# The last tile of a recommendation kernel: a quarter of its layer products on GpSimd, and the last chunk's second tower layer with samples on partitions

**Trace summary.** The page is one execution under the profiler, slowest core; times in us unless marked ns, Lnnn a source line. Parts: engine busy times, 40 slices in busy tenths (PEclk is TensorE's granted clock), DMA queues, the critical chain, the costliest instruction groups (busy, mean ns, idle before and its releaser), DMA issues.

```text
span 590.9 us, 11123 instructions
## 1 busy us (share of the span) xinstructions
PE 507.7 (86%) x4120; PEld 232.3 (39%) x4120; DVE 554.8 (94%) x300; ACT 496.5 (84%) x1482; POOL 450.6 (76%) x305
## 2 busy tenths in 40 slices
PE   1699788888878898989989898998989899898975
PEld 1344343333334443344434344443444344343434
DVE  1799999999999999989999999999999999999974
ACT  1353989898998999797999989899998989999884
POOL 6776978889797988879797888979798887917100
PEclk9999999999999999999999999999999999999997
DMA  3633032130303122130303113030312213010000
GB/s 93 162 90 90 11 108 64 52 92 21 105 19 99 45 72 74 41 102 11 108 28 90 54 56 89 27 108 10 99 46 67 77 37 108 2 36 2 1 1 0
DMA packets 16081, 35.43 MB, mean 60 GB/s; under 512 B 7254, under 2 KB 7643, under 8 KB 16028
## 3 DMA queue, kind: packets, MB, share of 16 engines
q0 software_dynamic: 12288, 33.57, 19.7%
q1 hardware_dynamic: 3740, 1.15, 0.9%
HBM read 34.70 MB, written 0.01 MB: 59 GB/s over the span
## 4 chain that ended last, share of the span: by engine, by line
PE 32%; POOL 25%; DVE 23%; issue 11%; ACT 7%; DMA 1%; DVEq 0%; POOLq 0%; ACTq 0%
DVE prods L285 14%; POOL gathered L230 13%; PE ps L591 12%; POOL inner L218 12%; DVE zprods L304 8%; PE ps L566 6%; PE ps L690 5%; PE ps L634 4%; ACT zprods L430 3%; PE ps L621 3%; PE ps L677 2%; ACT xt L378 1%; ACT zprods L445 1%; DVE zprods L336 1%; ACT zprods L532 1%
## 5 line engine op out<-in xcount | busy, mean ns | idle before, releaser
L285 DVE TENSOR_TENSOR prods<-ps,xt 128x2048 f32<-128x2048 f32 x192 | 428.0, 2279 | 9.6 <-ACT xt L378 7.5
L230 POOL DMA_INDIRECT gathered<-in_tbl,idx x256 | 245.6, 959 | 78.3 <-issue 73.2
L430 ACT ACTIVATE zprods<-zprods,bias_sb 128x256 f32<-128x256 f32 x480 | 238.5, 510 | 0.0
L591 PE MATMUL ps<-prods,w_sb 128*32 128x512 f32 x1536 | 207.6, 607 | 23.1 <-DVE prods L285 23.0
L218 POOL TENSOR_TENSOR inner<-xt 128x3072 f32<-128x3072 f32 (+2 forms) x45 | 204.8, 4586 | 19.9 <-ACT xt L378 19.5
L566 PE MATMUL ps<-ident,gathered 128*128 128x128 f32 x512 | 84.9, 292 | 39.8 <-DVE prods L285 21.8
L304 DVE TENSOR_TENSOR zprods<-ps,u_sb 128x2048 f32<-128x2048 f32 (+1 forms) x60 | 112.7, 1878 | 2.0 <-ACT zt L439 2.0
L378 ACT ACTIVATE xt<-ps 128x512 f32<-128x512 f32 x128 | 75.7, 591 | 36.2 <-PE ps L566 36.2
L566 PEld LDWEIGHTS ps<-ident,gathered 128*128 128x128 f32 x512 | 57.8, 148 | 113.0 <-issue 101.8
L430 ACT ACTIVATION_READ_ACCUMULATOR zprods<-zprods,bias_sb 128x1 f32 x480 | 97.2, 203 | 0.0
L634 PEld LDWEIGHTS ps<-pick_sb,relus 128*128 128x128 f32 x544 | 66.8, 191 | 52.9 <-ACT relus L401 30.7
(11 more groups left out here) (33 smaller groups left out, 170.6 us busy)
## 6 DMA issues: line engine op xcount, KB each, us to landing
gathered<-in_tbl,idx POOLq DMA_INDIRECT x256
wt<-in_w_top SPq DMA_DIRECT2D x1, 512.0 KB, 4.3
idx<-in_ids SPq DMA_DIRECT2D x1, 128.0 KB, 2.1
zt<-in_dense SPq DMA_DIRECT2D x1, 128.0 KB, 3.3
wt<-in_w_top SPq DMA_DIRECT2D x1, 128.0 KB, 3.9
ident<-in_identity SPq DMA_DIRECT2D x1, 64.0 KB, 1.9
w_sb<-in_w SPq DMA_DIRECT2D x1, 64.0 KB, 1.9
out_y<-y SPq DMA_DIRECT2D x3, 1.5 KB
```

Of the source, the lines that this page charges most:

```text
L230: pool.indirect_dma_start(out=gathered[:, t % 2, f, :], out_offset=None, in_=tables[f], in_offset=bass.IndirectOffsetOnAxis(ap=idx[:, F * ...
L285: nc.vector.tensor_tensor(piece(prods[:, (NP * t + n) % RING, :]), over_f(x_bank(g, c)[:, :]), over_g(columns(t, f, c)), ALU.mult).then_in ...
L430: last = nc.scalar.activation(z, z, ACT.Relu, bias=bias12_sb[:, o:o + 1], accum_out=zt[:, s, O + o:O + o + 1])
L591: last = nc.tensor.matmul(ps_pairs[ROWS * q:ROWS * (q + 1), :], w0_sb[:, part, c, :], prods[:, (NP * t + n) % RING, BANK * q:BANK * (q + 1 ...
```

**Starting point.**

| what | value |
|---|---|
| time, median of 3 runs (lowest to highest) | 592.64 us (591.34 to 592.83) |
| the profiled execution: its own time, its span | 592.71 us, 590.9 us |
| busy share of PE, DVE, ACT, POOL | 86%, 94%, 84%, 76% |
| granted TensorE clock, mean of the span | 0.994 |
| granted clock from 581.60 to 584.30 us, and from 584.30 to 589.20 us | 0.59, 0.53 |
| last sum of layer 1, of layer 2 on VectorE ends | 573.70 us, 581.38 us |
| the last store: issued, end of the span | 589.43 us, 590.9 us |
| a load of 128 x 1 values on the same queue, issue to landing | 2.0 us |
| a 128x1024 product on VectorE, mean of one (last tile) | 1.22 us |
| a sum on VectorE, a sum on ScalarE (start to start) | 0.41 us, 0.49 us |

**Reference program.**

```python
e = jnp.stack([tbl_0[ids[:, 0]], ..., tbl_15[ids[:, 15]]], axis=1)      # x: [2048, 16, 256], f32
...
xk = x
for i in range(3):                                                       # Ws: [3, 16, 256], bs: [3, 16]
    z = jnp.einsum('bfe,bge->bfge', x, xk).reshape(B_, F_ * F_, E_)
    z = jnp.swapaxes(z, 1, 2)
    z = jnp.einsum('bcl,oc->bol', z, Ws[i]) + bs[i][None, :, None]
    z = jax.nn.relu(z)
    z = jnp.sum(z, axis=-1)                                              # [2048, 16]
    outs.append(z)
    xk = jnp.broadcast_to(z[:, :, None], (B_, F_, E_))
z = jnp.concatenate(outs, axis=1)                                        # [2048, 48]
h = jnp.concatenate([z, dense_ctx], axis=1)                              # [2048, 64]
h = jnp.maximum(h @ W_top1 + b_top1, 0.0)                                # 64 -> 512
h = jnp.maximum(h @ W_top2 + b_top2, 0.0)                                # 512 -> 256
y = h @ W_top3                                                           # 256 -> 1
```

**Patch.** Seven things change, all of them in or around the last tile. GpSimd makes outputs 12 to 15 of each layer's products of tile 15, VectorE the other three quarters; VectorE first copies layer 1's `z` to SBUF for it. VectorE makes sums 7 to 15 of layer 1 and 8 to 15 of layer 2 (before: 8 to 15 and 9 to 15). Tile 14's last half layer product goes behind the last pair product of tile 15 instead of ahead of it. The last three of tile 14's sums go from ScalarE to VectorE. For layer 2 VectorE reads `u` of tile 15 from PSUM, where TensorE transposes it a second time. In the last chunk the second tower layer has `h1` as weights and 256 columns of `W_top2`, the bias enters as a matmul with one row of ones, and one VectorE instruction clips, multiplies with `W_top3` and sums. The result is then one value on each of 128 partitions, and the last store writes it from there.

```diff
 LAYER_AFTER = (2, 3, 8, 10)
+LAYER_AFTER_LAST = (2, 3, 8, 11)
+SHARED = 5
-SCALAR_SUMS = (8, 9)
+SCALAR_SUMS = (7, 8)
...
+        w_row, weighted = squares[:, 0, 0:H2], squares[:, 1, 0:H2]
+        b_row, ones = squares[0:1, 0, H2:2 * H2], squares[0:1, 0, 2 * H2:2 * H2 + P]
...
+        def last_product(engine, layer, q, u):
+            z = ps_z[LAST % 2][:, 0:O] if layer == 0 and engine is nc.vector else zt[:, LAST, O * layer:O * (layer + 1)]
+            outputs = slice(QUARTER * q, QUARTER * (q + 1))
+            return engine.tensor_tensor(zprods[:, layer, outputs, :, :],
+                                        z.unsqueeze(1).unsqueeze(3).to_broadcast([P, QUARTER, F, F]),
+                                        u[:, outputs, :].unsqueeze(2).to_broadcast([P, QUARTER, F, F]), ALU.mult)
...
+            for layer in range(L - 1):                                    (GpSimd)
+                if layer == 0:
+                    pool.wait_ge(u_ready, NB)
+                    pool.wait_ge(z0_kept, 1)
+                else:
+                    pool.wait_ge(scalar_summed, 1)
+                    pool.wait_ge(vector_summed, 2)
+                pool.wait_ge(zsummed, NZ * (LAST - 1) + 2 * layer + 2)
+                last_product(nc.gpsimd, layer, 3, u_sb[:, LAST % 2, layer, :, :]).then_inc(pool_ready, 1)
...
+            sp.wait_ge(y_ready, 1)
+            sp.dma_start(out[LAST, :].unsqueeze(1), y_last[:]).then_inc(stored, 16)
...
             def last_sums(layer):
-                dve.wait_ge(last_ready, 4 * (layer + 1))
+                dve.wait_ge(last_ready, 3 * (layer + 1))
                 for o in range(SCALAR_SUMS[layer], O):
+                    if o == 3 * QUARTER:
+                        dve.wait_ge(pool_ready, layer + 1)
+                    last = add_bias_clip_sum(LAST, layer, o)
...
+            dve.wait_ge(zprods_ready, NZ * LAST)
+            dve.wait_ge(zscaled, LAST)
+            for o in range(HALF + SHARED, O):
+                last = add_bias_clip_sum(LAST - 1, 1, o)
+            last.then_inc(vector_summed, 1)
             for layer in range(L - 1):
-                for q in range(4):
-                    last_product(layer, q)
+                if layer == 0:
...
+                    nc.vector.tensor_copy(zt[:, LAST, 0:O], ps_z[LAST % 2][:, 0:O]).then_inc(z0_kept, 1)
...
+                for q in range(3):
+                    dve.wait_ge(zsummed, NZ * (LAST - 1) + 2 * layer + q // 2 + 1)
+                    u = ps_z[(LAST - 1) % 2][:, :].rearrange("p (f l o) -> p l o f", f=F, l=L - 1)[:, layer, :, :]
+                    last_product(nc.vector, layer, q, u if layer else u_sb[:, LAST % 2, layer, :, :]).then_inc(
+                        last_ready, 1)
                 last_sums(layer)
-            for j in (2, 4, 6):
+            for j in (2, 4):
                 last_top(j)
+            dve.wait_ge(top_done, NJOBS * (NCHUNK - 1) + 6)
+            nc.vector.scalar_tensor_tensor(weighted, ps_z[LAST % 2][:, 0:H2], zero[:, 0:1], w_row, ALU.max,
+                                           ALU.mult, accum_out=y_last[:]).then_inc(y_ready, 1)
...
-            for j in (0, 1, 3, 5, 7):                                     (ScalarE)
+            for j in (0, 1, 3):
                 top(NCHUNK - 1, j)
...
+            def last_top():                                               (TensorE)
+                n = NCHUNK - 1
+                into = ps_z[LAST % 2][:, 0:H2]
...
+                nc.tensor.matmul(into, ones, b_row, start=True, stop=False)
+                for j in range(5):
+                    top(n, j)
+                for c in range(4):
...
+                    last = nc.tensor.matmul(into, h1[:, c, 0:P], wt2[:, c, :], start=False, stop=(c == 3))
+                last.then_inc(top_done, 1)
...
-            for n in (NCHUNK - 2, NCHUNK - 1):
-                for j in range(NJOBS):
-                    top(n, j)
+            pe.wait_ge(zprods_ready, NZ * LAST)
+            for i in range(FB):
+                last = nc.tensor.transpose(ps_z[(LAST - 1) % 2][:, P * i:P * (i + 1)], u_all[:, P * i:P * (i + 1)],
+                                           ident[:])
+            last.then_inc(u_turned, 1)
+            for j in range(NJOBS):
+                top(NCHUNK - 2, j)
+            last_top()
```

More of the change, by code:

```diff
@@ L107, in tower @@
 def tower(nc, tables, ids, dense, w0, wu, bias0, bias12, identity, pick0, w_top1, w_top2, w_top3, b_top1, b_top2,
-          out):
+          b_row2, w_row3, out):
     f32, i32, u32 = mybir.dt.float32, mybir.dt.int32, mybir.dt.uint32
@@ L148, in tower @@
         zero = sb("zero", [P, 1])
+        y_last = sb("y_last", [P, 1])
+        w_row, weighted = squares[:, 0, 0:H2], squares[:, 1, 0:H2]
+        b_row, ones = squares[0:1, 0, H2:2 * H2], squares[0:1, 0, 2 * H2:2 * H2 + P]
         ps = [ctx.enter_context(nc.psum_tensor(f"ps{i}", [P, BANK], f32)) for i in range(8)]
@@ L156, in tower @@
         top_loaded = sem("top_loaded")
+        last_loaded = sem("last_loaded")
         rows_loaded = [[sem(f"rows_loaded{r}{k}") for k in range(NK)] for r in range(2)]
@@ L179, in tower @@
         zero_set = sem("zero_set")
+        z0_kept = sem("z0_kept")
         last_ready = sem("last_ready")
+        pool_ready = sem("pool_ready")
         scalar_summed = sem("scalar_summed")
@@ L183, in tower @@
         vector_top = sem("vector_top")
+        y_ready = sem("y_ready")
         top_done = sem("top_done")
@@ L251, in _ @@
                     gather(t + 1, block_order(t + 1)[ahead:])
+            for layer in range(L - 1):
+                if layer == 0:
[6 more added lines that the diff above has]
+                last_product(nc.gpsimd, layer, 3, u_sb[:, LAST % 2, layer, :, :]).then_inc(pool_ready, 1)
         @block.sync
@@ L268, in store @@
                 first, tiles = CHUNKS[n]
-                sp.wait_ge(top_ready, NJOBS * (n + 1) - (3 if n == NCHUNK - 1 else 0))
+                sp.wait_ge(top_ready, NJOBS * (n + 1))
                 sp.dma_start(out[first:first + tiles, :].rearrange("a p -> (a p)").unsqueeze(0),
                              y[:, 0:P * tiles]).then_inc(stored, 16)
-            for n in range(NCHUNK):
+            for n in range(NCHUNK - 1):
+                if n == NCHUNK - 3:
+                    sp.wait_ge(squares_done, NB)
+                    sp.dma_start(w_row, w_row3).then_inc(last_loaded, 16)
+                    sp.dma_start(squares[0:1, 0, H2:2 * H2 + P], b_row2).then_inc(last_loaded, 16)
                 store(n)
+            sp.wait_ge(y_ready, 1)
+            sp.dma_start(out[LAST, :].unsqueeze(1), y_last[:]).then_inc(stored, 16)
             sp.wait_ge(stored, 16 * NCHUNK)
@@ L321, in _ @@
                     product(t, n)
[L322 to L339, removed]
+                    after = LAYER_AFTER_LAST if t == LAST else LAYER_AFTER
@@ L341, in last_sums, with add_bias_clip_sum @@
+                    if t and n in after:
+                        layer_product(t - 1, after.index(n))
+            def add_bias_clip_sum(s, layer, o):
+                z = zprods[:, layer, o, :, :].rearrange("p g f -> p (g f)")
+                n = O * layer + o
+                return nc.vector.scalar_tensor_tensor(z, z, bias12_sb[:, n:n + 1], zero[:].to_broadcast([P, FF]),
+                                                      ALU.add, ALU.max, accum_out=zt[:, s, O + n:O + n + 1])
             def last_sums(layer):
-                dve.wait_ge(last_ready, 4 * (layer + 1))
+                dve.wait_ge(last_ready, 3 * (layer + 1))
@@ L353, in last_top @@
                 dve.wait_ge(top_done, NJOBS * n + j + 1)
-                into, bias = (h1[:, j - 1, 0:P], bt1[:, j - 1:j]) if j < 5 else (h2[:, j - 5, 0:P], bt2[:, j - 5:j - 4])
-                nc.vector.tensor_scalar(into, top_bank(n, j)[:, 0:P], bias, 0.0, ALU.add,
+                nc.vector.tensor_scalar(h1[:, j - 1, 0:P], top_bank(n, j)[:, 0:P], bt1[:, j - 1:j], 0.0, ALU.add,
                                         ALU.max).then_inc(vector_top, 1)
-            for layer in range(L - 1):
-                for q in range(4):
-                    last_product(layer, q)
+            dve.wait_ge(zprods_ready, NZ * LAST)
[3 more added lines that the diff above has]
+            last.then_inc(vector_summed, 1)
+            for layer in range(L - 1):
+                if layer == 0:
+                    dve.wait_ge(u_ready, NB)
+                    dve.wait_ge(added, NG * NB)
+                    nc.vector.tensor_copy(zt[:, LAST, 0:O], ps_z[LAST % 2][:, 0:O]).then_inc(z0_kept, 1)
+                else:
+                    dve.wait_ge(u_turned, NB + 1)
+                    dve.wait_ge(scalar_summed, 1)
+                    dve.wait_ge(vector_summed, 2)
+                for q in range(3):
[3 more added lines that the diff above has]
+                        last_ready, 1)
                 last_sums(layer)
-            for j in (2, 4, 6):
+            for j in (2, 4):
                 last_top(j)
```

(35 more changed lines are left out.)

**Forecast.** The prediction took one serial chain to bound the kernel: VectorE's layer products, its sums, then the tower. Gains of 1.25 and 0.9 us less 0.4 gave 590.9 us at half clock, 588.7 at full; it forecast 589.6 us, range 588.2 to 591.1.

**Effect.** Change in run time: +0.63%.

The changed kernel takes 595.92 us (594.97 to 596.47) against 592.64 us (590.80 to 592.85), five executions of each: the ratio is 1.0063, with a 95% interval of 1.0047 to 1.0080. It is slower by 0.63%. The kernel before has executions of 590.8 to 591.3 us and of 592.3 to 593.0 us, so its median is 592.64 us here and 591.19 us beside the experiments, and the ratios are taken over all executions and not from the two medians. The profiled execution took 595.92 us, with a span of 594.1 us; before it was 592.71 us and 590.9 us.

What follows compares the result with a forecast made beforehand.

Steps and rivals of the forecast that it cites:

- The scattered store may cost 0.4 us more: At the tower's end, the last store written from 128 partitions was put at possibly 0.4 us extra, against a 0.9 us gain.
- Layer 1 starts where it did, and ends on VectorE near 573.1 us; layer 2's sums end near 580.1 us, 1.25 us sooner: Tile 15's layers: start still near 565.7 us; each saves a VectorE product and adds a sum, 1.25 us gained by layer 2.
- GpSimd's product is no limit: In tile 15's layers, GpSimd's product takes 2.4 us by its smallest form and is wanted only after more than 5 us.
- the way to a slower kernel that was named: GpSimd's product with twice broadcast operands takes 7.1 us, both layers wait about 1.7 us: 594.3 us; slower by over 0.3%: 0.04.
- The second tower layer takes some 3.5 us at half clock, by twice the columns of the rows before: Last chunk's tower: eight matmul rows of 256 columns take some 3.5 us, where twenty rows took 4.77 us at half clock.
- The clock may stay up for part of the tail because TensorE idles for only about 2 us: In the tail, a later bias matmul and earlier tower leave TensorE about 2 us idle, not 3.1; clock high for part.
- the 2.2 us that a full clock was to give: If the clock stays full in the tail, the first and second tower layers are together 2.2 us shorter: 588.7 us.
- the prediction's sum: Whole tail at half clock: 1.25 us from the layers, 0.9 us from the tower, less 0.4 us: 1.75 us gained, 590.9 us.

**Why the prediction was wrong: the landing of the scattered store was priced far too low.**

The main cause of the outcome is the last store. The change writes the last 128 results as 128 pieces of 4 bytes, side by side in 512 bytes of memory, where one contiguous row was written before. SyncE then waited 6.5 us for the landing instead of 0.8 us, and from the store's issue to the end of the span it was 7.2 us instead of 1.5 us. Put alone into the kernel before (with zeros as its values), this store made it slower, at 597.87 us against 591.19 us (ratio 1.0102, 1.0072 to 1.0131). Taken out of the changed kernel, with a transpose and a copy and a row store in its place and all else kept, it left a kernel that takes 589.49 us against the same 591.19 us (ratio 0.9968, 0.9956 to 0.9981): faster. The forecast was 589.6 us, with a range of 588.2 to 591.1 us; measured were 595.92 us.

Point by point:

- *The scattered store may cost 0.4 us more.* This is the step that failed. The term measured 5.8 us (from the store's issue to the end of the span, 7.23 less 1.47 us). The prediction names no row for the 0.4 us; the nearest in the kernel before is a load of 128 x 1 values that landed 2.0 us after its issue, 0.5 us more than the row store's 1.5 us. A load reads such pieces from memory and writes them to 128 partitions; the store writes them into one short run of memory, and no row of the kernel before showed that. With the same 128 pieces of 4 bytes put 64 bytes apart the wait was 1.1 us, 0.3 us more than the row's: there the 0.4 us would have held.
- *Layer 1 starts where it did, and ends on VectorE near 573.1 us; layer 2's sums end near 580.1 us, 1.25 us sooner.* This held: 565.74, 573.10 and 580.14 us. (ScalarE's sums of layer 1, put at 573.3 us, ended at 572.96 us, ahead of VectorE's.) Moving tile 14's half product brought nothing for tile 15's start, because TensorE's matmuls there already ran back to back; VectorE's three extra sums fitted into its idle time.
- *GpSimd's product is no limit.* It held: each took 1.93 us, with 2.4 us forecast, and was ready before VectorE came to its sums (in layer 1 at 567.98 us, when VectorE began its first sum at 569.34 us). So the way to a slower kernel that was named, a GpSimd product of 7.1 us, was not the one that came.
- *The second tower layer takes some 3.5 us at half clock, by twice the columns of the rows before.* The measured 3.10 us is near this by luck. Twenty rows in 4.77 us make 0.24 us for a row, and eight rows at twice that 3.8 us, not 3.5. The trace bears this out: the layer ran at half clock from 583.22 to about 585.55 us and at full clock from there to 586.32 us. Counting the 0.77 us at full clock twice puts the whole layer at 3.9 us at half clock, an estimate. In the kernel with the row store the count comes out the same (3.26 us, of them 0.62 us at full clock). The term was 0.4 us too small, and the clock, coming back in time, hid it.
- *The clock may stay up for part of the tail because TensorE idles for only about 2 us.* The idle time was near (1.7 us, from 578.63 to 580.37 us), but the clock did not stay up through it: its mean was 0.54 from 578.50 to 581.60 us. From that mean the fall is placed at about 578.75 us (full clock for 0.25 of the 3.10 us gives 0.54), 0.1 us after the bias matmul ended; before the change the same stretch had 1.00, with TensorE idle for nearly all of it. A short gap was no protection, and the work ahead of it makes no difference between the two: from 574.00 to 578.50 us TensorE was busy for 3.53 of 4.50 us, before the change for 3.59. With only the scattered store put into the kernel before, so that all work ahead of the store was the same, the clock was at half already from 573.2 to 576.4 us, with TensorE busy for 3.20 of the 3.20 us; the kernel before had full clock there (1.00 from 567 to 581.6 us). So the moment of the fall differs between executions of the same work, and the prediction had read it from one. Of the 2.2 us that a full clock was to give, 0.8 us came, from its return at about 585.55 us.

At half clock and with the store as forecast, the prediction's sum had come to 590.9 us; the measured 595.92 us is 5.0 us above that: the store's term was 5.4 us too small (5.8 less 0.4 us), and the second tower layer took 0.4 us less than was put for it. That the kernel with the row store takes 589.49 us, as good as the forecast 589.6 us, is luck too: the forecast was a gain of 3.0 us on 592.64 us, and the row store's gain is 1.9 us (0.32% of 591.19 us), the 2.56 us by which the computing path became shorter less 0.7 us for the transpose and the copy.

The Trainium skill, "DMA: Bandwidth & Descriptors", section "Specifications", says that transfers below 512 bytes miss the full rate and are done as read-modify-write. The runs agree only in part: pieces of 4 bytes 64 bytes apart and pieces of 64 bytes side by side, both below 512 bytes, were waited for 1.1 us, against 0.8 us for the row. A read-modify-write of a place that several pieces share would fit the 6.5 us, but no run here shows the mechanism: the runs show that nearness of the small pieces makes the wait, and where in the path of the writes it arises stays open. Spread evenly, the extra 5.4 us (6.5 less 1.1) would be 42 ns for each of 128 pieces, an estimate.

**What to carry to other kernels.**

When a result changes its layout at the very end, price the store together with the computation, and in its own direction: here the landing of the last store lay on the path in full, and a load with the same access pattern (2.0 us from issue to landing) told nothing of it. One value from each of 128 partitions into neighbouring places was waited for 6.5 us; turning it into a row cost 0.7 us on TensorE and ScalarE, and the row was waited for 0.8 us, which turned the change from 0.63% slower into 0.32% faster.

**What the runs showed of the hardware.**

- 128 pieces of 4 bytes stored side by side were waited for 6.5 us, 6.8 us in the kernel before with only that store changed; the same pieces 64 bytes apart 1.1 us; 128 pieces of 64 bytes side by side 1.1 us; one row of 512 bytes 0.8 us. In the changed kernel the packets' own recorded time was over by 588.0 us, 1.1 us after the store's issue, and the landing came more than 5 us later: the DMA's busy share did not show this cost, the wait of the queue's owner did.
- In the changed kernel the granted clock fell to half about 0.1 us after TensorE's last matmul (3.53 us of busy time in the 4.50 us up to 578.50 us). In the kernel before, with 3.59 us of busy time in the same 4.50 us, it stayed full for 3.1 us of almost no work and fell at about 582.1 us (full clock for 0.49 of the 2.70 us gives the mean of 0.59).
- With the same work up to the last store, another execution had half clock from 573.2 to 576.4 us while TensorE was busy for all of it (0.50, 3.20 of 3.20 us). When the clock falls could not be told here from the length of the gap, nor from the work.
- Eight matmul rows of 128 x 256 took 3.10 us with their last 0.77 us at full clock, and 3.26 us with 0.62 us; both give about 3.9 us for the whole at half clock, an estimate.
